# A gated delta-rule recurrence regrouped into four units of 512 columns, with answers read out of the retrieval matmul

## What was changed

The recurrence is written anew with the same number of state columns. A step is four units of 512 columns; a unit has one decay multiply, one add and one tanh of 128x512. In each group of 32 stationary columns, 16 hold the keys of step `s` and 16 the queries of step `s - 1`, so one matmul of 128 moving columns gives the retrieved values and the answers of the step before in different rows; the separate query matmuls and the copies to the ring are gone, and the mask of VectorE lets both kinds of row through to `delta`, which holds 8 steps and is what is stored. The turned keys are scaled by zero in the rows that belong to queries. The update of a unit is done in two rounds (`side` 0 and 1), with the retrieve of the unit two places further between them. The key and query blocks are built by ScalarE, in 10 slots of each 16 steps, no longer by VectorE. Keys are turned two steps at a time.

```diff
-GRP = 4
+GRP = 2
...
+    TL = 4
+    UNITS = 4
+    UW = G * RV // UNITS
+    XW = UW // TL
+    SLOTS = SR * UNITS
...
+        kq = sb("rc_kq", [P, SR, HH * TL, 2, J, J])
+        state = sb("rc_state", [P, UNITS, UW])
+        delta = sb("rc_delta", [P, 2, BLK, UNITS, XW])
...
 # GpSimd
+                    for u in range(UNITS):
+                        pool.wait_ge(state_ready, turn(i, s * UNITS + u))
+                        pool.tensor_tensor(faded[:, u, :].rearrange("p (x g v) -> p x g v", x=TL, v=RV),
+                                           state[:, u, :].rearrange("p (x g v) -> p x g v", x=TL, v=RV),
+                                           bc(decay.unsqueeze(3), P, TL, 2, RV),
+                                           ALU.mult).then_inc(faded_ready, 1)
...
 # VectorE
-                        if s % BLK in (1, 2) and h == 0:
-                            last = build(kb, nb % 2, kc, nb % 2, par, neg_head, s % BLK - 1)
...
+                for k in range(SLOTS):
+                    own_part(i, k + 1)
+                    add(i, k)
...
 # ScalarE
-                        copy_answer(i, s, h)
...
+            def place_heads(a, par, j, first, n):
+
+                src, head = ((kc, neg_head), (qc, one_head))[a]
+                at = (par * TCH + a + first) % SR
+                return act.activation(kq[:, at:at + n, :, a, :, j],
+                                      src[:, par, :, first:first + n].rearrange("p (c m) t -> p t c m", m=J), ACT.Copy,
+                                      scale=head[:, j:j + 1])
...
+                for k in range(SLOTS):
+                    s, u = k // UNITS, k % UNITS
+                    act.wait_ge(arg_ready, turn(i, k) + 2)
+                    act.activation(state[:, u, :], arg[:, u, :], ACT.Tanh).then_inc(state_ready, 1)
                     grp = s // GRP
+                    if s % GRP == 1 and u == 0:
+                        act.wait_ge(kt_ps, i * GROUPS + grp + 2)
                         copy_turned((grp + 1) % 2)
+                    n = s % TCH - 3
+                    if u == 2 and 0 <= n < 2 * J + 2:
...
+                        build(par, n)
...
 # TensorE
+            def retrieve(k):
+
+                s, u = k // UNITS % SR, k % UNITS
+                for x in range(TL):
+                    last = nc.tensor.matmul(ps[32 * x:32 * x + 32, RB + u % 2, 0:XW],
+                                            kq[:, s, u // 2 * TL + x, :, :, :].rearrange("p a m j -> p (a m j)"),
+                                            state[:, u, x * XW:(x + 1) * XW], start=False, stop=True, skip_group_check=True)
+                last.then_inc(r_ps, 1)
+
+            def update(k, side):
+
+                s, u = k // UNITS, k % UNITS
+                for b in range(2):
+                    x = 2 * b + side
+                    last = nc.tensor.matmul(ps[:, u % 2 * 2 + b, side * XW:(side + 1) * XW],
+                                            kt[32 * x:32 * x + 32, s // GRP % 2, s % GRP, u // 2, :],
+                                            delta[32 * x:32 * x + 32, s // BLK % 2, s % BLK, u, :], start=True, stop=True,
+                                            skip_group_check=True)
+                return last
...
+                for k in range(SLOTS):
...
+                    ahead = k + 2
...
+                    pe.wait_ge(delta_ready, turn(i, k))
+                    pe.wait_ge(arg_ready, turn(i, k))
+                    update(k, 0).then_inc(up_half, 1)
...
+                    place_values(ahead)
+                    pe.wait_ge(state_ready, turn(i, ahead))
+                    retrieve(ahead)
+                    pe.wait_ge(up_half, turn(i, k))
+                    update(k, 1).then_inc(up_ps, 1)
+                    if m < GRP * HH:
...
+                        last = turn_keys(s - s % GRP + GRP, m)
```

More of the change, by code:

```diff
@@ L40 @@
 NC = 4
-CG = G // NC
-CW = CG * RV
 TCH = 16
@@ L1366, in recurrence @@
         vc = sb("rc_vc", [PARTS * PC, 2, NC, TCH, RV], BF16)
[L1367 to L1373, removed]
+        sum_parts = sb("rc_sum_parts", [PARTS * PC, 2, PC], BF16)
@@ L1374, in recurrence @@
+        kq = sb("rc_kq", [P, SR, HH * TL, 2, J, J])
+        kt = sb("rc_kt", [P, 2, GRP, HH, P])
+        state = sb("rc_state", [P, UNITS, UW])
+        faded, arg = sb("rc_faded", [P, UNITS, UW]), sb("rc_arg", [P, UNITS, UW])
+        delta = sb("rc_delta", [P, 2, BLK, UNITS, XW])
         ident = sb("rc_ident", [P, P])
         neg_head, one_head = sb("rc_neg_head", [P, J]), sb("rc_one_head", [P, J])
-        own4, neg_own = sb("rc_own4", [P, NC, CG]), sb("rc_neg_own", [P, CG])
+        own8, own, key_rows = sb("rc_own8", [P, TL, 2, J]), sb("rc_own", [P, J]), sb("rc_key_rows", [P, 1])
@@ L1387, in recurrence, with turn @@
         ring_out = [sem("rc_ring_out0"), sem("rc_ring_out1")]
         block = ctx.enter_context(nc.Block())
[L1390 to L1403, removed]
+        def turn(i, k):
+            return i * SLOTS + k + 1
         @block.sync
@@ L1406, in _, with load_kq, load_dv @@
         def _(sp):
-            def load(par, chunk, t0):
-                for dst, src in ((kc, k_d), (qc, q_d), (dc, d_d)):
-                    sp.dma_start(dst[:, par, :, :].rearrange("p g t -> p (g t)"), src[chunk]).then_inc(chunk_in[par], 16)
+            def load_kq(par, chunk):
+                for dst, src in ((kc, k_d), (qc, q_d)):
+                    sp.dma_start(dst[:, par, :, :].rearrange("p g t -> p (g t)"), src[chunk]).then_inc(kq_in[par], 16)
+            def load_dv(par, chunk, t0):
+                sp.dma_start(dc[:, par, :, :].rearrange("p g t -> p (g t)"), d_d[chunk]).then_inc(dv_in[par], 16)
@@ L1413, in load @@
                         sp.dma_start(vc[part * PC:(part + 1) * PC, par, c, :, :],
-                                     v_d[part * HH + c * HH // NC, bass.ds(t0, TCH), r0:r0 + PC].rearrange("t r v -> r t v")).then_inc(chunk_in[par], 16)
+                                     v_d[part * HH + c * HH // NC, bass.ds(t0, TCH), r0:r0 + PC].rearrange("t r v -> r t v")).then_inc(dv_in[par], 16)
             def store(slot, t0, n):
[L1417 to L1421, removed]
+                for g in range(G):
+                    x, m = g % B // TL, g % TL
+                    row, u = 32 * x + 16 + J * m, 2 * (g // B) + m // 2
+                    sp.dma_start(sq_d[J * g:J * g + J, bass.ds(t0, n), :],
+                                 delta[row:row + J, slot, 0:n, u, m % 2 * RV:(m % 2 + 1) * RV]).then_inc(ring_out[slot], 16)
             for par in range(2):
                 sp.sem_inc(ring_out[par], 16)
-                load(par, par, par * TCH)
+                load_kq(par, par)
+                load_dv(par, par, par * TCH)
+            sp.wait_ge(kq_built, 1)
+            load_kq(0, 2)
             with sp.Fori(0, T // SR) as i:
                 for blk in range(NB):
-                    sp.wait_ge(q_copied, turn(i, (blk + 1) * BLK, 0))
+                    sp.wait_ge(delta_ready, turn(i, (blk + 1) * BLK * UNITS - 1))
                     store(blk % 2, i * SR + blk * BLK, BLK)
@@ L1444, in _ @@
             diagonal(pool, link, ident[:, :], 0, [[-1, P]])
-            link(pool.memset(sum_parts[:, :], 0.0))
+            link(pool.memset(sum_parts[:, :, :], 0.0))
             for part in range(PARTS):
-                diagonal(pool, link, sum_parts[:, :], -PC * part, [[-1, PC]])
+                for side in range(2):
+                    diagonal(pool, link, sum_parts[:, side, 0:PC // 2], -PC * part - PC // 2 * side, [[-1, PC // 2]])
             for m, value in ((neg_head, -1.0), (one_head, 1.0)):
@@ L1463, in _ @@
                     if s % TCH == 0:
[L1464 to L1472, removed]
+                        pool.wait_ge(dv_in[par], i * DV_LD + DV_LD)
@@ L1474, in _ @@
         @block.vector
         def _(dve):
+            link = Chain(dve, dve_step)
+            for u in range(UNITS):
+                nc.vector.memset(state[:, u, :], 0.0).then_inc(state_ready, 1)
             dve.wait_ge(consts_ready, 1)
[L1477 to L1481, removed]
@@ L1495, in _ @@
[L1495 to L1501, removed]
-            with dve.Fori(0, T // SR) as i:
[L1503 to L1516, removed]
-                        if s % BLK in (1, 2) and h == 0:
-                            last = build(kb, nb % 2, kc, nb % 2, par, neg_head, s % BLK - 1)
-                            if s % BLK == 2:
-                                last.then_inc(k_built, 1)
-                        if s % BLK in (3, 4) and h == 0:
-                            last = build(qb, nb % 2, qc, nb % 2, par, one_head, s % BLK - 3)
-                            if s % BLK == 4:
-                                last.then_inc(q_built, 1)
-                        for p in range(PAIRS):
-                            dve.wait_ge(up_ps, piece(i, s, h, p))
-                            dve.wait_ge(faded_ready, piece(i, s, h, p))
```

(173 more changed lines are left out.)

64 lines of the change are left out of this document (25 added, 39 removed).

## The program it belongs to

```python
def step(S, inp):
    k_t, v_t, q_t, d_t = inp          # kn, qn: normalised keys and queries
    retrieved = jnp.einsum('bhnv,bhn->bhv', S, kn)
    delta = v_t - retrieved
    S = jnp.tanh(d_t[..., None, None] * S + kn[..., None] * delta[..., None, :])
    Sq = jnp.einsum('bhnv,bhn->bhv', S, qn)
    out = Sq * (Sq * jax.nn.sigmoid(Sq))
    return (S, out)
```

## Where the time went without the edit

| | before |
|---|---|
| device time, median of 3 runs (lowest to highest) | 6925.76 us (6923.4 to 6930.5) |
| profiled execution: its own time, and its span | 6927.56 us, 6925.9 us |
| PE / DVE / ACT / POOL busy over the whole span | 71% / 72% / 49% / 58% |
| first and last start of the update matmuls (L1618) | 2953.7 us and 5690.1 us |
| largest groups of the page, all in the recurrence | POOL L1469 2242.2 us, DVE L1528 1312.4 us, ACT L1555 1258.8 us |

### Its profile

How to read it: one execution, slowest core, us unless ns; L and a number is a source line. 1 busy time by engine, 2 the same in 40 slices (tenths; PEclk the granted TensorE clock), 3 DMA queues, 4 the chain that set the end, 5 groups by cost and what they waited for, 6 DMA issues and landing times. The chain is left out here.

```text
span 6925.9 us, 126082 instructions
## 1 busy us (share of the span) xinstructions
PE 4935.4 (71%) x37980; PEld 2468.8 (36%) x37980; DVE 4981.9 (72%) x7659; ACT 3421.2 (49%) x6470; POOL 4041.2 (58%) x3095
## 2 busy tenths in 40 slices
PE   5777777677774899667777777777777765667776
PEld 2333333344442333233333333333333323544544
DVE  7999999778886444377777777777777763368887
ACT  4555555333332556455555555555555554423333
POOL 4555555444443222288888888888888874544444
PEclk8988888888886999899999999999999996778888
DMA  0000000000001223311111111111111113300000
GB/s 13 7 6 8 6 8 5 15 10 11 9 11 61 70 86 93 101 27 27 27 27 27 27 27 27 27 27 27 27 29 27 30 28 90 79 19 10 11 9 9
DMA packets 564059, 205.00 MB, mean 30 GB/s; under 512 B 405848, under 2 KB 533018, under 8 KB 563226
## 3 DMA queue, kind: packets, MB, share of 16 engines
q1 hardware_dynamic: 561122, 193.24, 11.6%
q10 hardware_dynamic: 2304, 4.22, 0.2%
HBM read 109.20 MB, written 91.28 MB: 29 GB/s over the span
## 5 line engine op out<-in xcount | busy, mean ns | idle before, releaser
L1469 POOL TENSOR_TENSOR rc_faded<-rc_state,rc_dc 128x512 f32<-128x512 f32 x2048 | 2242.2, 1116 | 505.1 <-ACT rc_state L1555 499.6
L1528 DVE TENSOR_TENSOR rc_arg<-rc_faded,rc_ps 128x512 f32<-128x512 f32 x2048 | 1312.4, 681 | 694.3 <-PE rc_ps L1618 693.4
L1555 ACT ACTIVATE rc_state<-rc_arg 128x512 f32<-128x512 f32 x2048 | 1258.8, 632 | 1089.9 <-DVE rc_arg L1528 1089.9
L1618 PE MATMUL rc_ps<-rc_delta,rc_kt 32*128 32x256 f32 x8192 | 737.7, 429 | 741.0 <-DVE rc_delta L1509 729.3
L294 POOL TENSOR_TENSOR ss_prod<-ss_state,ss_c_all 128x512 f32<-128x512 f32 x512 | 659.0, 1298 | 541.6 <-ACT ss_c_all L317 290.2
L1618 PEld LDWEIGHTS rc_ps<-rc_delta,rc_kt 32*128 32x128 f32 x8192 | 327.7, 184 | 1200.3 <-DVE rc_arg L1528 1157.5
L682 POOL TENSOR_TENSOR f_pv<-f_s,f_v 128x2048 f32<-128x2048 f32 x128 | 574.2, 4498 | 164.0 <-ACT f_s L720 161.1
L1602 PE MATMUL rc_ps<-rc_state,rc_kb 128*32 128x256 f32 x8192 | 630.3, 384 | 48.2 <-issue 48.2
L1581 PE MATMUL rc_ps<-rc_state,rc_qb 128*32 128x256 f32 x8208 | 625.7, 381 | 1.6 <-ACT rc_ring L1542 1.6
L391 DVE TENSOR_TENSOR_SCAN ss_state<-ss_dA,ss_ps 128x512 f32<-128x512 f32 x512 | 620.0, 1214 | 0.5
L934 PE MATMUL f_ps<-f_qk,f_ident 128*128 128x256 f32 x2048 | 545.3, 432 | 88.5 <-DVE f_qk L815 88.5
(11 more groups left out here) (247 smaller groups left out, 8271.9 us busy)
## 6 DMA issues: line engine op xcount, KB each, us to landing
sq_d<-rc_ring SPq DMA_DIRECT2D x2048, 8.0 KB
rc_vc<-v_d SPq DMA_DIRECT2D x408, 64.0 KB, 2.1
v_d<-pr_parts SPq DMA_DIRECT2D x384, 64.0 KB
po_s<-sq_d SPq DMA_DIRECT2D x128, 128.0 KB, 3.3
rc_kc<-k_d SPq DMA_DIRECT2D x34, 256.0 KB, 2.7
rc_qc<-q_d SPq DMA_DIRECT2D x34, 256.0 KB, 3.2
rc_dc<-d_d SPq DMA_DIRECT2D x34, 256.0 KB, 3.3
f_xt<-x SPq DMA_DIRECT2D x32, 256.0 KB, 2.9
```

The lines of the kernel that those rows point to most:

```text
L1469: pool.tensor_tensor(pair(faded, h, p).rearrange("p c (g v) -> p c g v", v=RV), pair(state[:, (s + 1) % 2, :, :], h, p).rearrange("p c (g ...
L1528: nc.vector.tensor_tensor(pair(arg, h, p), pair(faded, h, p), ps[:, 2 * p:2 * p + 2, half(h)], ALU.add).then_inc(arg_ready, 1)
L1555: act.activation(pair(state[:, s % 2, :, :], h, p), pair(arg, h, p), ACT.Tanh).then_inc(state_ready, 1)
L1618: last = nc.tensor.matmul(ps[:, c, half(h)], kt[32 * c:32 * c + 32, grp % 2, s % GRP, :], delta[32 * c:32 * c + 32, s % 2, half(h)], start ...
```

## On the chip

The kernel now needs 22.0% more time.

The changed kernel takes 8453.47 us (median of 4 runs, 8446.19 to 8456.13) against 6928.13 us for the kernel before (median of 4): 1.2201 times the time, 95% interval 1.218 to 1.2222. It is slower by 1525 us, where 365 us less had been forecast.

What follows compares the result with a forecast made beforehand. The chain over two units was to bound the recurrence at 4.4 to 4.6 us a step; with 0.15 and 0.05 us added, about 4.65 us, 2380 us in all, 365 us less: 6560 us, range 6430 to 6670 us.

Steps and rivals of the forecast that it cites:

- a chain over two units: In the recurrence, tanh through retrieve, second update round and add to tanh: 2.2 to 2.3 us, 4.4 to 4.6 a step.
- floors: Work per recurrence step: GpSimd four times 1.04 us or 4.16 us, VectorE about 3.7 us, ScalarE less than 4.
- rounds and held-up tanhs: Added per recurrence step: 0.15 us for the loop's rounds, 0.05 us for tanhs behind ScalarE's builds and copies.
- 0.74 us less 0.2 us: In the chain, second update round to the add: 0.74 us, less some 0.2 us for half the columns.
- The strongest way to the other side: In the recurrence, slow 128-column matmuls and ScalarE builds make a step about 5.8 us, 7150 us total; slower given 0.04.
- short matmuls no quicker than long ones: On TensorE, matmuls of 128 columns take as long as those of 256, making the chain 5.6 us a step.
- slow builds on ScalarE: Strided builds on ScalarE take 1.5 us like VectorE's and hold the tanhs up; with slow matmuls, about 5.8 us a step.

## Review

### Why the prediction was wrong

The forecast was 6560 us: a step of 4.65 us in place of 5.36 us. It came from a chain over two units (tanh, retrieve, second update round, add, tanh) of 2.2 to 2.3 us, with GpSimd, VectorE and ScalarE as floors below it. The sum is also some 60 us short of its own terms: they give 2.285 us for two units, 4.57 us a step, and with the 0.20 us added for rounds and held-up tanhs 4.77 us, not 4.65. That changes neither the direction nor much of the gain.

**The clock, which is the main cause.** The forecast took the matmul durations of the kernel before, read at a granted clock of 0.98 to 0.99, and scaled them for fewer columns. That the clock would stay there was assumed, with no reason given. In the changed kernel the recurrence ran at 0.50, 1.2 GHz, from end to end. With 12 matmuls ahead of the loop, the same instructions ran at 1.00 for some 25 us and then at 0.50: eight units took 10.60 us at 2.4 GHz, and take 16.44 us at 1.2 GHz. That is 0.73 us a unit, or by estimate 1495 us for 2048 units, nearly all of the 1540 us by which the recurrence grew. Adding 0.43 us of unread matmuls to each unit (0.86 us at the lower clock) brought the clock back for about two thirds of the time, and the whole took less in spite of the added work: it fell from 8453 to 8201 us.

**TensorE's queue, which the forecast left out.** It summed VectorE, ScalarE and GpSimd a step, but not TensorE. In the changed kernel a unit with a transpose goes through values and retrieve, second update round, transpose and the next unit's first update round, and at 2.4 GHz these take 0.39, 0.42, 0.25 and 0.42 us up to the start of the next: 1.48 us, above the 1.16 us a unit of the forecast. Over eight units it was 1.325 us. With the pause of 3.4 us in each loop round of 128 units that makes 1.35 us a unit, 5.4 us a step, where the kernel before takes 5.36 us. So by this estimate the change would have gained nothing even at the full clock: 2048 times 0.73 us off the 8453 us gives about 6960 us. The forecast gain of 365 us went into these rounds, and nearly all of the loss of 1525 us came from the clock.

**The chain was sized right, but did not set the period.** From an update round to its add it had 0.74 us less 0.2 us, 0.54 us; at 2.4 GHz a trace shows 0.53 us (update at 2961.44, add at 2961.97 us). In the same trace a retrieve once did wait for a tanh, and the whole chain can be read there: from that tanh at 2966.78 us over retrieve, second update round and add to the tanh two units on at 2969.07 us it is 2.29 us, the forecast's 2.2 to 2.3 us. With the four transposes of every two steps put together, which takes away many of the changes of kind between matmuls, a unit took 1.21 us at 2.4 GHz, near the 1.16 us forecast. By that unit the total would have been about 6710 us, a gain of some 215 us (1.21 us and 0.03 us of pause, times 2048, and 4174 us for the rest); this is an estimate, since that kernel lost the clock as well and took 7844 us.

**The strongest way to the other side** named short matmuls no quicker than long ones and slow builds on ScalarE, 7150 us. The builds were slow, 1.20 to 1.25 us, and cost nothing that shows at this pace, since ScalarE waited for VectorE in nearly every unit. Short matmuls did get shorter at equal clock: from an update to the next kind of matmul 0.42 us for 128 columns against 0.65 us for 256 (before, from the update at 3503.71 us to the line below). Neither was it.

```profile
3504.36 0.29 PE L1567 MATMUL rc_ps<-rc_vc,rc_sum_parts 96*32 96x256 bf16 x4
```

**What stays open.** Which property of the stream loses the clock is not settled. It is not the cold start: the clock fell after a warm one, and the kernel before entered its loop at 0.50 as well (first matmul at 2949.6 us) and ran at 1.00 from 2954 us on. Its windows, with their length, TensorE's busy time, clock, DMA share and GB/s:

```profile
2948.00:2952.00 4.00, 2.39 (x24) 0.50 0.96 210
...
2954.00:2956.00 2.00, 1.50 (x28) 1.00 0.43 69
```

Nor is it the pause at the start of a loop round, which the kernel before has too: in one such pause its clock fell at about 3121 us and was back by 3128 us, and where the loop was entered at 2.4 GHz the clock fell before the first such pause. Neither the scattered transposes nor the second update round is needed for it: with one round and the transposes together the clock fell after 4 us of the loop. What then still differs from the kernel before is 128 columns in place of 256 in each matmul, with changes of kind that follow each other more closely for it, and the query matmuls that are gone. A kernel with the merged keys and queries but 256 columns was not tried.

### What to carry to other kernels

When work on TensorE is cut into shorter matmuls, count TensorE's own queue for one period, group by group with every change of kind between matmuls, before any chain over engines. And look at the granted clock as a quantity that the change itself may move: a stream that looks full in the records can still run at 1.2 GHz, and then every duration read from the old trace is wrong at once. Whether transposes are better done several in a row depends on what stands around them: four together saved 600 us where single ones kept two update rounds apart (8453 to 7853 us), but in a kernel with one update round, where TensorE had time for single ones, four together took 115 us more (7926 us, with the 12 matmuls ahead of the loop, against 7811 us).

### What the runs showed of the hardware

The busy share of the records does not tell the clock: the recurrence before ran at 0.99 with TensorE busy for 1949 of 2739 us, the one after at 0.50 with 4217 of 4279 us. The ends of TensorE's records are modelled in this profile, so a full row of nines in the slices may hide pauses. The Trainium skill, in "TensorE: Matmul & The Clock Gate" (Part 1: The HAM clock gate), gives two levels, 1.2 and 2.4 GHz, with the lower as the default; the windows here agree, 0.50 and 1.00, and where a long window shows a value between, shorter ones show these two.

Two update rounds side by side cost no more than one: 0.74 us for eight instructions and 0.73 us for four at 1.2 GHz, 0.43 and 0.42 us at 2.4 GHz; a retrieve or transpose between them makes each pay in full. The Trainium skill, in "TensorEngine Tiling (Array Packing)" (Key Properties), says that a change of tiling mode drains the engine. The 0.73 us that four short matmuls take up to the next kind agree with it; no run here separates that drain from the rest of the 0.73 us.
